# Self-attention units of a fused transformer block: SP instead of ACT issues the transfers of the negated maxima's rows

## The chip, the core and the metric

The kernel runs on one core of a Trainium2 chip. TensorE (PE) multiplies matrices, VectorE (DVE), ScalarE (ACT) and GpSimd (POOL) work elementwise, and SyncE (SP) issues transfers. Each engine takes its own instructions in their written order and waits on semaphores where it needs another's work. SP and ACT can both issue transfers (DMAs); each has a hardware queue of its own, named q1 (SP) and q10 (ACT) in the profile. The metric is the device time of one execution in microseconds, lower is better.

## The reference

The input `x` is (2, 1024, 256). It passes a layer norm, then a block of self-attention (16 heads of 64), cross-attention to 77 context tokens and a gated feed-forward part, each after a conditioned layer norm and with a residual; after that comes a quantised feed-forward part. What the change touches is the softmax of the self-attention:

```python
scores = jnp.einsum('bhqd,bhkd->bhqk', q, k) / math.sqrt(DH)
attn = jax.nn.softmax(scores, axis=-1)
out = jnp.einsum('bhqk,bhkd->bhqd', attn, v)
```

## The kernel before

**Units.** Self-attention is cut into 16 units (`UNITS`), numbered g = 0 to 15: one batch and one pair of heads each, all 1024 tokens. Heads of a unit are h = 0 and 1. A unit's operands lie in `head_operands` (`HB`), which has two buffers that the units take in turn (`g % 2`).

**What a unit does.** PE projects queries and keys (steps `q`, `k`, L810); ACT and DVE split them into a high and a low half (`qk_pairs`, L1178 and L1786). SP then copies them by six transfers, three for each head, into `head_operands` (`restack`, L676). PE forms the scores once to find their row maxima (steps `max`, L831; DVE reduces them, L1801, and negates the joined maxima, L1812). A step `row` turns the 128 x 8 negated maxima of a head: PE transposes them (L840), ACT copies them to `neg_max_rows` (L1189), and a transfer of 2 KB puts them as one row into `head_operands` (L1191), in part QM. There a row of ones in part KL meets it, so that the second pass over the scores (steps `scores`, L869 and L870, 16 chunks a unit, 8 for each head) comes out with the maximum already subtracted. ACT takes the exponential (L1207), POOL or DVE the part that 16 bits lose (`rest`, L1533 and L1824), and PE multiplies with the values (L892 to L894).

**Order.** The tuple `SELF_UNIT` writes out the steps of a unit. It reaches into the next one: steps with a first number of 1 belong to unit g+1. In a unit's order the steps `q`, `k` of unit g+1 stand near the front; `("row", 0, 1)`, the row of this unit's head 1, stands ahead of `scores` 7; `scores` 8, the first chunk of head 1, is the first that reads it; `("row", 1, 0)`, the row of the next unit's head 0, stands near the end, ahead of `scores` 15. `scores` 16 of the tuple is the first chunk of the next unit and reads that row.

All engines walk the same list `STEPS`; SELF_LAGS moves some kinds of steps by a few places on single engines. SP has no lags: it takes the list in order and acts only on the steps that are transfers: the restack at the last `k` of a unit, and weight loads.

Four places set the waits of PE here, `heads` being counted by the restack's transfers and `rows` by the row's:

```python
pe.wait_ge(s.heads[h], 16 * a.restack_dmas * (g + 1) + CREDIT)   # L827, first max step of a head
...
pe.wait_ge(s.negmax, CREDIT + 2 * g + what[1] + 1)               # L839, row step
...
pe.wait_ge(s.rows[h], 16 * (g + 1) + CREDIT)                     # L863, first scores chunk of a head
```

Of the kernel before, what the change touches and what calls it, by code (L numbers as in the profile page):

```python
# [25 lines left out]
H, DH = 16, 64  # L26
# [3 lines left out]
TPB = S // P  # L30
# [10 lines left out]
CREDIT = 2  # L41
# [12 lines left out]
QS, QM, KH, KL = range(4)  # L54
# [339 lines left out]
def build(nc, x, cond, ctx_in, w, out):  # L394
    AT = [Attention(0, "self", S), Attention(1, "cross", CTX)]
# [5 lines left out]
    with es:  # L401
# [14 lines left out]
        HB = sb("head_operands", [P, 2, 2, 4, S], F16)  # L416
# [211 lines left out]
        @block.sync  # L628
        def _(sp):
            def load(dst, name, rows, semaphore):  # L630
                sp.dma_start(dst.rearrange("p (k n) -> p k n", k=rows),
                             w[name].rearrange("(k p) n -> p k n", p=P)).then_inc(semaphore, 16)

            def load_x(i):
                t = NT // 4
                sp.dma_start(xr[:, t * i:t * i + t, :],
                             x.rearrange("b (t p) d -> p (b t) d", p=P)[:, t * i:t * i + t, :]).then_inc(x_loaded[i], 16)

            load_x(0)
            load_x(1)  # L640
            for i, n in enumerate(("attn1_wq", "attn1_wk", "attn1_wv")):
                load(raw[:, i, :], n, KC, w_loaded[i])
            load_x(2)
            load_x(3)
            for i in (1, 2):
                sp.dma_start(nw[:, i, :, :], w[f"norm{i + 1}_w"].rearrange("(k p) n -> p k n", p=P)).then_inc(small_loaded, 16)
                sp.dma_start(nbr[:, i, :], w[f"norm{i + 1}_b"].partition_broadcast(B)).then_inc(small_loaded, 16)
            sp.dma_start(cst, ctx_in.rearrange("b s d -> s b d")).then_inc(small_loaded, 16)
            sp.dma_start(fbr[:, :], w["ff_b1"].rearrange("(c p) -> c p", p=P)).then_inc(small_loaded, 16)
            for i, n in enumerate(("attn1_bo", "attn2_bo", "ff_b2", "ffn_b2")):  # L650
                sp.dma_start(bias[:, i, :], w[n].partition_broadcast(P)).then_inc(small_loaded, 16)
            load(raw[:, 3, :], "attn1_wo", FC, w_loaded[3])

            def restack(ai, g):

                a, s, par = AT[ai], AT[ai].sem, g % 2
                sp.wait_ge(s.qk, a.qk_items * (g + 1))
                if ai == 1 and g < 2:
                    sp.wait_ge(AT[0].sem.scores, AT[0].chunks * (UNITS - 1 + g))
                if ai == 1 and g >= 2:  # L660
                    sp.wait_ge(s.scores, a.chunks * (g - 1))
                for h in range(2):
                    if ai == 1:
                        sp.wait_ge(s.heads[h], 16 * a.restack_dmas * g + CREDIT)
                    rows, n = slice(h * DH, (h + 1) * DH), a.keys
                    hb = HB[:, par, h, :, :]
                    moves = [(hb[0:DH, QS:QM + 1, :], queries(a, g, 0)[rows, :].unsqueeze(1).to_broadcast([DH, 2, S]))]
                    if ai == 0:
                        moves += [(hb[0:DH, KH:KL + 1, :], ST[rows, K_HI:K_LO + 1, :]),
                                  (hb[DH:P, QS:KH + 1:KH - QS, :], ST[rows, Q_LO:K_HI + 1, :])]  # L670
                    else:
                        moves += [(hb[0:DH, KH:KL + 1, 0:n], STk[rows, par, :, 0:n]),
                                  (hb[DH:P, QS, :], queries(a, g, 1)[rows, :]),
                                  (hb[DH:P, KH, 0:n], keys(a, g, 0)[rows, 0:n])]
                    for dst, src in moves:
                        sp.dma_start(dst, src).then_inc(s.heads[h], 16)  # L676

            def after_split(n):

                sp.wait_ge(split_done, n + 1)  # L680
                if n == 4:
                    load(stage[:, 0, :], "attn2_wv", KC, stage_loaded[0])
                elif n == 5:
                    load(stage[:, 1, :], "attn2_wo", FC, stage_loaded[1])
                elif n == 7:
                    for i in range(2):
                        sp.dma_start(stage[:, i, :], w["ff_w1"][i * P:(i + 1) * P, :]).then_inc(stage_loaded[i], 16)
                elif n == 8:
                    load(stage[:, 0, :], "ff_w2", FC, stage_loaded[0])
                elif n == 9:  # L690
                    load(stage[:, 1, :], "ffn_w1", FC, stage_loaded[1])
                elif n == 10:
                    load(stage[:, 0, :], "ffn_w2", KC, stage_loaded[0])

            for a in AT:
                for semaphore in a.sem.heads:
                    sp.sem_inc(semaphore, CREDIT)
            for st in STEPS:
                if st.kind == "item" and st.what == AT[st.ai].restacked:
                    restack(st.ai, st.g)  # L700
                elif st.kind == "split" and st.c > 3:
                    after_split(st.c)
                elif st.kind == "setup" and st.what == "columns":
                    sp.wait_ge(ctx_T, 1)
                    sp.wait_ge(emb_rows, 4)
                    load(stage[:, 0, :], "attn2_wq", KC, stage_loaded[0])
                    load(stage[:, 1, :], "attn2_wk", KC, stage_loaded[1])
            s = AT[1].sem
            sp.wait_ge(s.scores, AT[1].chunks * (UNITS - 1))
            sp.wait_ge(s.rows[1], 16 * UNITS + CREDIT)  # L710
            sp.dma_start(xs, x.rearrange("b (t p) d -> p (b t) d", p=P)).then_inc(x_again, 16)
            sp.wait_ge(s.o, CREDIT + 2 * UNITS)
            sp.dma_start(fb1, w["ffn_b1"].partition_broadcast(P)).then_inc(b1_loaded, 16)
            after_split(10)

            o = out.rearrange("b (t p) d -> p (b t) d", p=P)
            for i in range(NT):
                sp.wait_ge(out_ready, i + 1)
                sp.dma_start(o[:, i, :], outb[:, i % 2, :]).then_inc(finished[i % 2], 16)
            for f in finished:  # L720
                sp.wait_ge(f, 16 * (NT // 2))
# [400 lines left out]
        def _(act):  # L1122
# [40 lines left out]
            def item(ai, g, what, m, n_item):  # L1163
# [4 lines left out]
                if kind in ("q", "k"):  # L1168

                    n = g if ai == 0 else g - 1  # L1170
                    for h in range(2):
                        if ai == 1 and g < 2:
                            act.wait_ge(AT[0].sem.heads[h], 16 * AT[0].restack_dmas * UNITS + CREDIT)
                        elif n > 0:
                            act.wait_ge(s.heads[h], 16 * a.restack_dmas * n + CREDIT)
                    wid = HALF if kind == "q" or ai == 0 else CTX
                    dst = (queries if kind == "q" else keys)(a, g, 0)
                    A(dst[:, what[1] * HALF:what[1] * HALF + wid], m[:, 0:wid],  # L1178
                      ACT.Copy, scale=1 / WS).then_inc(s.qk_hi, 1)
                elif kind == "v":  # L1180
                    n = a.v_tiles
                    A(VB[0:a.ks, par, what[1] * n:(what[1] + 1) * n, :, DH:2 * DH],
                      m[0:a.ks, 0:n * P].rearrange("p (t h d) -> p t h d", h=2, d=DH),
                      ACT.Copy, scale=1 / WS).then_inc(s.v_hi, 1)
                elif kind == "row":
                    if ai == 1 and g == 0:
                        act.wait_ge(AT[0].sem.rows[what[1]], 16 * UNITS + CREDIT)
                    act.wait_ge(s.rows[what[1]], 16 * g + CREDIT)
                    A(nmT[:, what[1], :], m[0:TPB, 0:P], ACT.Copy).then_inc(s.row, 1)  # L1189
                    act.wait_ge(s.row, CREDIT + 2 * g + what[1] + 1)  # L1190
                    act.dma_start(HB[DH:DH + 1, par, what[1], QM, :].rearrange("a (t q) -> a t q", t=TPB),  # L1191
                                  nmT[:, what[1], :]).then_inc(s.rows[what[1]], 16)
                else:
                    batch, hp = 2 * ai + g // NP, g % NP
                    if batch and hp % 4 == 0:
                        act.wait_ge(proj_done, (2 * (batch - 1) + hp // 4 + 1) * TPB)
                    A(OT[:, hp, 0, what[1] * HALF:(what[1] + 1) * HALF], m[:, :], ACT.Copy).then_inc(s.o_hi, 1)
# [966 lines left out]
```

## Time and profile before

| | |
|---|---|
| time, median of 3 runs | 1213.71 us (1213.38 to 1216.46) |
| profiled execution, time | 1215.54 us |
| profiled execution, span | 1213.7 us |
| PE busy | 1115.4 us (92%) |
| DVE, POOL, ACT busy | 860.0 (71%), 694.3 (57%), 593.2 us (49%) |
| queue q1 (SP's), packets and data | 40413, 60.91 MB |
| queue q10 (ACT's), packets and data | 1304, 0.66 MB |

Busy times leave out waits and the issuing of transfers. The self units take the stretch from about 60 to 800 us. A unit's period there is some 47 us.

### The profile page before, as it was taken

The numbers are of one execution on the slowest core, as the hardware profiler recorded it, in microseconds if no ns is written. First come the engines' busy times: TensorE is split into PE (matmuls) and PEld (weight loads), VectorE is DVE, ScalarE is ACT, GpSimd is POOL, SyncE is SP. The second block draws the span as 40 slices with busy tenths as digits, with TensorE's granted clock in tenths as the row PEclk, the third lists the DMA queues.
The fourth block names the chain that finished last, engine by engine and source line by source line (L and its number), as shares of the span: only waits on it lengthen the run. The fifth ranks groups of instructions, "written<-read, shape, count | busy, mean of one in ns | idle before, by whom it ended". The sixth has DMA issues, their size and how long they took to land.

```text
span 1213.7 us, 30639 instructions
## 1 busy us (share of the span) xinstructions
PE 1115.4 (92%) x12732; PEld 730.1 (60%) x12739; DVE 860.0 (71%) x1685; ACT 593.2 (49%) x855; POOL 694.3 (57%) x641
## 2 busy tenths in 40 slices
PE   4789999999999999999999999898899979999996
PEld 1246666666656666657656666566566656756664
DVE  5567767667667567678676576858867876786876
ACT  3345445544454444544444445544544444257677
POOL 5656866756665667677675656345635643533433
PEclk9799999999999999999999999999999999999998
DMA  8240220220220201202202203122533343000001
GB/s 283 53 122 2 54 50 6 54 54 2 54 45 11 54 17 38 54 2 54 54 2 54 54 2 88 50 44 61 138 72 81 63 126 123 1 1 9 15 14 35
DMA packets 41854, 63.52 MB, mean 52 GB/s; under 512 B 11459, under 2 KB 22383, under 8 KB 41461
## 3 DMA queue, kind: packets, MB, share of 16 engines
q1 hardware_dynamic: 40413, 60.91, 19.9%
q8 instruction: 101, 1.65, 0.6%
q10 hardware_dynamic: 1304, 0.66, 0.2%
q14 instruction: 36, 0.29, 0.1%
HBM read 20.63 MB, written 2.10 MB: 19 GB/s over the span
## 4 chain that ended last, share of the span: by engine, by line
PE 65%; DVE 17%; DMA 5%; ACT 5%; issue 4%; SPq 3%; POOL 1%; DVEq 0%; ACTq 0%
PE outs L810 9%; PE scores L869 7%; PE scores L870 7%; PE mixed L831 7%; PE scores L931 5%; PE outs L787 4%; DVE maxes L1801 4%; PE outs L894 4%; PE outs L892 4%; PE outs L893 4%; PE outs L945 3%; PE outs L820 3%; SPq L676 3%; DVE exps_rest L1824 2%; DMA head_operands<-ctx_keys 2%
## 5 line engine op out<-in xcount | busy, mean ns | idle before, releaser
L1533 POOL TENSOR_TENSOR exps_rest<-exps 128x1024 f16<-128x1024 f32 (+1 forms) x297 | 512.7, 1732 | 313.9 <-ACT exps L1207 312.9
L1207 ACT ACTIVATE exps<-scores 128x1024 f32<-128x1024 f32 (+1 forms) x320 | 296.8, 937 | 262.9 <-PE scores L870 251.3
L1801 DVE TENSOR_REDUCE maxes<-mixed 128x1 f32<-128x512 f32 x512 | 334.4, 683 | 93.6 <-PE mixed L831 89.4
L892 PE MATMUL outs<-values,exps 128*128 128x65 f16 (+1 forms) x2176 | 226.8, 193 | 1.7 <-POOL exps_rest L1533 1.7
L893 PE MATMUL outs<-values,exps 128*128 128x64 f16 (+1 forms) x2176 | 226.8, 192 | 0.0
L894 PE MATMUL outs<-values,exps_rest 128*128 128x65 f16 (+1 forms) x2176 | 226.6, 194 | 0.0
L869 PE MATMUL scores<-head_operands 128*128 128x512 f16 (+1 forms) x576 | 218.4, 379 | 7.2 <-DMA head_operands<-neg_max_rows 6.8
L870 PE MATMUL scores<-head_operands 128*128 128x512 f16 (+1 forms) x576 | 218.2, 379 | 0.0
L893 PEld LDWEIGHTS outs<-values,exps 128*128 128x128 bf16 (+1 forms) x2176 | 200.4, 98 | 25.7
L892 PEld LDWEIGHTS outs<-values,exps 128*128 128x128 bf16 (+1 forms) x2176 | 201.5, 98 | 23.7 <-POOL exps_rest L1533 2.5
L894 PEld LDWEIGHTS outs<-values,exps_rest 128*128 128x128 f16 (+1 forms) x2176 | 200.4, 97 | 0.0
L831 PE MATMUL mixed<-head_operands 128*128 128x512 f16 x512 | 180.0, 388 | 18.2 <-DVE maxes L1801 9.8
L810 PE MATMUL outs<-hT,weights 128*128 128x512 f16 x492 | 123.7, 389 | 3.8 <-DVE qk_pairs L1786 2.4
L1786 DVE SCALAR_TENSOR_TENSOR qk_pairs<-outs,qk_pairs 128x512 f16<-128x512 f32 x82 | 56.4, 688 | 85.1 <-ACT qk_pairs L1178 85.1
L831 PEld LDWEIGHTS mixed<-head_operands 128*128 128x128 f16 x512 | 48.9, 97 | 80.4 <-DVE maxes L1801 36.4
L787 PE MATMUL outs<-weights,attn_outT 128*128 128x256 f16 x744 | 91.2, 273 | 0.1
L869 PEld LDWEIGHTS scores<-head_operands 128*128 128x128 f16 (+1 forms) x576 | 57.5, 100 | 50.9 <-issue 7.0
L870 PEld LDWEIGHTS scores<-head_operands 128*128 128x128 f16 (+1 forms) x576 | 57.7, 100 | 49.8
L931 PE MATMUL scores<-hT,weights 128*128 128x512 f16 x384 | 86.8, 379 | 0.0
L1178 ACT ACTIVATE qk_pairs<-outs 128x512 f16<-128x512 f32 x82 | 49.0, 597 | 76.1 <-PE outs L810 76.1
L810 PEld LDWEIGHTS outs<-hT,weights 128*128 128x128 f16 x492 | 45.6, 100 | 60.8 <-DVE attn_outT L1817 8.7
L787 PEld LDWEIGHTS outs<-weights,attn_outT 128*128 128x128 f16 x744 | 70.1, 98 | 11.0 <-DVE residual L1846 0.3
(200 smaller groups left out, 1590.5 us busy)
## 6 DMA issues: line engine op xcount, KB each, us to landing
head_operands<-qk_pairs SPq DMA_DIRECT2D x128, 256.0 KB, 4.5
head_operands<-qk_pairs SPq DMA_DIRECT2D x32, 128.0 KB, 2.5
stage<-in_L_xcond_ff_w_dram SPq DMA_DIRECT2D x3, 1024.0 KB, 5.3
residual<-in_x_dram SPq DMA_DIRECT2D x4, 512.0 KB, 9.8
stage<-in_L_ffn_w_dram SPq DMA_DIRECT2D x2, 1024.0 KB, 5.0
head_operands<-in_x_dram SPq DMA_DIRECT2D x1, 2048.0 KB, 9.3
out_dram<-out_tile SPq DMA_DIRECT2D x16, 128.0 KB, 1.7
attn_outT<-in_L_xcond_attn_wq_dram SPq DMA_DIRECT2D x1, 1024.0 KB, 8.3
```

The lines of the kernel that those rows point to most:

```text
L787: last = mm(ITEM[bank][:, 0:D], OT[:, c, xh, t * P:(t + 1) * P], W[:, 3, wh, c * D:(c + 1) * D], start=(n_ == 0 and c == 4 * half), stop=( ...
L810: last = mm(m[:, 0:rhs.shape[-1]], W[:, 0 if kind == "q" else 1, wh, wc[c]], rhs, start=(n_ == 0 and c == 0), stop=(n_ == 2 and c == KC - 1))
L831: last = mm(m[:, :], hb[:, QS, t * P:(t + 1) * P], hb[:, KH, kh * HALF:(kh + 1) * HALF], start=True, stop=True)
L869: mm(o, kb[:, KH, :], hb[:, QS, :], start=True, stop=False)
L870: last = mm(o, kb[:, KL, :], hb[:, QM, :], start=False, stop=True)
L892: mm(o, eb[:, sl], vb[:, DH:VW], start=(kt == 0 and q == 0), stop=False, skip_group_check=True)
L893: mm(o[:, 0:DH], eb[:, sl], vb[:, 0:DH], start=False, stop=False, skip_group_check=True)
L894: last = mm(o, R[0:a.ks, slot, sl], vb[:, DH:VW], start=False, stop=(kt == a.kt - 1), skip_group_check=True)
L931: last = mm(SP_[f % 2][:, half * HALF:(half + 1) * HALF], WU[:, wh, k, half * F + f * P:half * F + (f + 1) * P], hT[:, xh, k, tc * HALF:(t ...
L1207: A(E[0:a.ks, c % RING, 0:n], SP_[c % 2][0:a.ks, 0:n], ACT.Exp, scale=SCALE).then_inc(s.exps, 1)
L1533: G.tensor_tensor(R[0:a.ks, c % RING, 0:n], e, e.bitcast(BF16).rearrange("p (n two) -> p n two", two=2)[:, :, 1], ALU.subtract).then_inc(s ...
L1801: V.tensor_reduce(mx[:, h, t, kh:kh + 1], m[:, :], AX_X, ALU.max).then_inc(s.maxed, 1)
```

## The change

The steps `row` of the self units no longer issue their transfer on ACT. SP issues it, at the place that the step has in the list of steps. The copy on ACT (L1189), its waits and the semaphores stay. Rows of cross-attention stay with ACT. There are 32 such transfers, two a unit.

```diff
@@ -675,6 +675,13 @@
+            def row_out(g, h):
+
+                s = AT[0].sem
+                sp.wait_ge(s.row, CREDIT + 2 * g + h + 1)
+                sp.dma_start(HB[DH:DH + 1, g % 2, h, QM, :].rearrange("a (t q) -> a t q", t=TPB),
+                             nmT[:, h, :]).then_inc(s.rows[h], 16)
+
@@ -698,6 +705,8 @@
                 if st.kind == "item" and st.what == AT[st.ai].restacked:
                     restack(st.ai, st.g)
+                elif st.kind == "item" and st.ai == 0 and st.what[0] == "row":
+                    row_out(st.g, st.what[1])
@@ -1187,6 +1196,8 @@
                     A(nmT[:, what[1], :], m[0:TPB, 0:P], ACT.Copy).then_inc(s.row, 1)
+                    if ai == 0:
+                        return
                     act.wait_ge(s.row, CREDIT + 2 * g + what[1] + 1)
                     act.dma_start(HB[DH:DH + 1, par, what[1], QM, :].rearrange("a (t q) -> a t q", t=TPB),
                                   nmT[:, what[1], :]).then_inc(s.rows[what[1]], 16)
```

On SP, in the middle of the self units, the program before has one restack behind the other; each begins at the row that waits for `self_qk`, which counts DVE's low halves of queries and keys:

```order
L676 DMA head_operands<-qk_pairs 64x2x1024 [waits self_qk]
L676 DMA head_operands<-qk_pairs 64x2048
L676 DMA head_operands<-qk_pairs 64x2x1024 x2
L676 DMA head_operands<-qk_pairs 64x2048
L676 DMA head_operands<-qk_pairs 64x2x1024 [waits self_qk]
```

Changed, two rows' transfers stand between two restacks. The first, behind the six transfers of the restack for unit g+1, is the row of unit g's head 1; the second is the row of unit g+1's head 0:

```order
L676 DMA head_operands<-qk_pairs 64x2x1024 [waits self_qk]
L676 DMA head_operands<-qk_pairs 64x2048
L676 DMA head_operands<-qk_pairs 64x2x1024 x2
L676 DMA head_operands<-qk_pairs 64x2048
L676 DMA head_operands<-qk_pairs 64x2x1024
L682 DMA head_operands<-neg_max_rows 1x8x128 [waits self_row] x2
```

So each row's transfer is now in SP's queue, and the one of head 1 is issued after the whole restack.

On ACT, in unit 1, the piece of the program before around a row of head 1 (the first L1191 below) and a row of head 0 (the second) reads:

```order
L1189 ACTIVATE neg_max_rows<-mixed 8x128
L1191 DMA head_operands<-neg_max_rows 1x8x128
L1182 ACTIVATE values<-outs 128x8x64
...
L1189 ACTIVATE neg_max_rows<-mixed 8x128
L1191 DMA head_operands<-neg_max_rows 1x8x128
L1207 ACTIVATE exps<-scores 128x1024
```

In the changed program the two L1191 rows are gone from it and the rest stands in the same order. At the end of the self units, in unit 15, SP's rows of the changed program are these; the `ctx_keys` and `qk_pairs` transfers are the restack of the first cross unit:

```order
L682 DMA head_operands<-neg_max_rows 1x8x128
L676 DMA head_operands<-qk_pairs 64x2x1024
L676 DMA head_operands<-ctx_keys 64x2x77
L676 DMA head_operands<-qk_pairs 64x1024
L676 DMA head_operands<-ctx_keys 64x77
L676 DMA head_operands<-qk_pairs 64x2x1024
L676 DMA head_operands<-ctx_keys 64x2x77
L676 DMA head_operands<-qk_pairs 64x1024
L676 DMA head_operands<-ctx_keys 64x77
L682 DMA head_operands<-neg_max_rows 1x8x128
```

The last of them is the row of unit 15's head 1, now behind the eight transfers of that restack.

## Rows read from the trace of the kernel before

**Rows 1.** Page, chain that ended last, share of the span by engine (q: its sequencer).

```profile
PE 65%; DVE 17%; DMA 5%; ACT 5%; issue 4%; SPq 3%; POOL 1%; DVEq 0%; ACTq 0%
```

**Rows 2.** Stretches; busy us of PE, PEld, DVE, ACT, POOL; then granted clock, DMA share, GB/s.

```profile
86.00:92.00 6.00, 3.93 (x65) 2.85 (x66) 3.13 (x6) 1.70 (x4) 2.12 (x2) 1.00 0.44 98
100.00:740.00 640.00, 615.52 (x7989) 398.84 (x7986) 439.69 (x778) 302.25 (x380) 422.26 (x256) 1.00 0.16 36
```

**Rows 3.** PE's waits from 91 to 741 us: us in total, times, longest.

```profile
PE mixed L840 <- DVE neg_max L1812: 7.1, 11, 0.7
...
PE scores L869 <- DMA head_operands<-neg_max_rows: 0.3, 1, 0.3
```

**Rows 4.** Timeline of ACT, unit 5: start us, us, instruction, idle time before and releaser.

```profile
313.16 0.63 ACTq L1191 DMA_DIRECT2D head_operands<-neg_max_rows  x1
314.20 0.60 ACT L1182 ACTIVATE values<-outs 128x512 f16<-128x512 f32 x1 [1.07 <-PE outs L820]
...
335.58 0.63 ACTq L1191 DMA_DIRECT2D head_operands<-neg_max_rows  x1
336.76 1.03 ACT L1207 ACTIVATE exps<-scores 128x1024 f32<-128x1024 f32 x1 [1.21 <-PE scores L870]
...
339.76 1.02 ACT L1207 ACTIVATE exps<-scores 128x1024 f32<-128x1024 f32 x1 [0.27 <-PE scores L870]
```

**Rows 5.** Timeline of SP from 300 to 340 us.

```profile
310.13 5.78 SPq L676 DMA_DIRECT2D head_operands<-qk_pairs  x6
```

**Rows 6.** Restack in unit 5, its sixth transfer: duration ns, start us, landing after.

```profile
L676 SPq DMA_DIRECT2D head_operands<-qk_pairs x1: 1112/1112/1112, 314.8 to 314.8; - x1
...
DMA to landing us min/median/max: 4.8/4.8/4.8
```

**Rows 7.** Timeline of PE, unit 5: the first matmul of `scores` 8.

```profile
317.49 0.38 PE L869 MATMUL scores<-head_operands 128*128 128x512 f16 x1
```

**Rows 8.** DMA queues from 315.4 to 315.9 us: packets, MB, share of 16 engines.

```profile
q1 hardware_dynamic: 88, 0.16, 100.9%
q10 hardware_dynamic: 16, 0.00, 2.7%
```

**Rows 9.** DMA queues from 315.9 to 319 us.

```profile
q1 hardware_dynamic: 281, 0.61, 87.2%
```

**Rows 10.** DMA queues from 336.8 to 337 us.

```profile
q10 hardware_dynamic: 16, 0.00, 6.1%
```

**Rows 11.** Two transfers in a row of a cross unit's restack; landing of both.

```profile
L676 SPq DMA_DIRECT2D head_operands<-qk_pairs x1: 690/690/690, 866.2 to 866.2; - x1
L676 SPq DMA_DIRECT2D head_operands<-ctx_keys x1: 602/602/602, 867.0 to 867.0; - x1
...
DMA to landing us min/median/max: 1.9/2.2/2.4
```

**Rows 12.** Restack in unit 1, its fifth and sixth transfer.

```profile
L676 SPq DMA_DIRECT2D head_operands<-qk_pairs x2: 1082/1155/1228, 132.2 to 133.5; - x2
...
DMA to landing us min/median/max: 4.8/4.9/4.9
```

**Rows 13.** Timeline of PE, unit 1, first matmul of `scores` 8.

```profile
136.35 0.38 PE L869 MATMUL scores<-head_operands 128*128 128x512 f16 x1
```

**Rows 14.** Restack in unit 14, its sixth transfer.

```profile
L676 SPq DMA_DIRECT2D head_operands<-qk_pairs x1: 1506/1506/1506, 737.7 to 737.7; - x1
...
DMA to landing us min/median/max: 5.2/5.2/5.2
```

**Rows 15.** Timeline of PE, unit 14, first matmul of `scores` 8.

```profile
741.37 0.38 PE L869 MATMUL scores<-head_operands 128*128 128x512 f16 x1
```

**Rows 16.** Timeline of SP, unit 15, last transfer of the first cross restack.

```profile
790.69 0.60 SPq L676 DMA_DIRECT2D head_operands<-ctx_keys  x1
```

**Rows 17.** Timeline of PE, unit 15, first matmul of `scores` 8.

```profile
790.41 0.38 PE L869 MATMUL scores<-head_operands 128*128 128x512 f16 x1
```

**Rows 18.** Timeline of PE, unit 0, first matmul of `scores` 8.

```profile
89.61 0.38 PE L869 MATMUL scores<-head_operands 128*128 128x512 f16 x1 [1.93 <-DMA head_operands<-neg_max_rows]
```

## The prediction

> **What bounds the kernel now.** I read the chain of work that ended last first: 65% of it is PE, 5% ACT, and ACT's sequencer, which issues the rows' transfers, has 0% [rows 1]. Then the busy times by stretch: from 100 to 740 us, 14 of the self units, PE is busy for 615.5 of 640 us at the full clock, ACT for 302 [rows 2]. So a self unit takes as long as PE's own instructions, and a pause that is added to PE comes out at the end unless one of the old pauses shrinks for it. Those old pauses, by the table of PE's waits, are small: the largest group is the wait of the `row` steps for DVE's negated maxima, 7.1 us in 11 times. The wait in question, that of `scores` for a row's transfer, stands there with 0.3 us, once [rows 3]. The transfer is hidden today. Unit 0 is the exception: there PE waits 1.93 us for the row of head 1 [rows 18].
>
> **What the change removes.** ACT loses 32 issues of 0.63 us, 20 us of its queue. Behind the row of head 1 the next work on ACT had waited 1.07 us for PE, behind the row of head 0 it had waited 1.21 us for PE [rows 4]. So the issue ends before the next operand is there, at both kinds of row. I count a gain of nothing; the cover is ACT's wait for PE. If ACT were the later one at each row, all 20 us could come back; that is the bound on this side.
>
> **What it adds on SP.** SP issues 32 transfers more; I take ACT's 0.63 us for each, since no row shows this one on SP. For the row of a unit's head 0 SP has nothing else to do: after the restack at 310.13 its timeline shows nothing up to 340 [rows 5]. The row of head 0 was issued at 335.58, and its 16 packets went out within 336.8 to 337.0, about 1.4 us later [rows 4, 10]. The exponentials of the chunk that reads it start at 339.76 on ACT, straight behind its scores, whose four matmuls take about 0.9 us (an estimate from their spacing of 0.22 us), so PE reaches them at about 338.7 [rows 4]. The slack is some 1.5 us, and a semaphore's way from ACT to SP is a small part of that. All 16 rows of head 0 cost nothing.
>
> **What it adds for the row of head 1.** Here SP is not free, and its queue isn't empty. Take unit 5. ACT issues the row at 313.16. SP issues the six transfers of the restack for unit 6 from 310.13 to 315.91 [rows 4, 5]. Changed, the row's transfer can't be issued before 315.9, 2.8 us later than now, and it then stands in q1 behind 1.5 MB (six times 256 KB). What does that queue do?
>
> The trace shows it for the present. With the restack in flight the row's 16 packets in q10 went out between 315.4 and 315.9, at most 2.7 us behind their issue; q1 moved 88 packets in the same half microsecond and had 281 more to move up to 319 [rows 8, 9]. The row passed the restack because it had a queue of its own. Inside q1 order rules: a small transfer of context keys behind a larger one, issued at 867.0 and 866.2, landed at 868.9 and 868.6 [rows 11], so the small one came 0.3 us behind the large one. The sixth transfer of unit 5's restack, issued at 314.8, landed 4.8 us later, at 319.6 [rows 6]. So the row lands at 319.6 + 0.3 = 319.9; its own issue by SP, done by about 316.5, lies beside this. I let the 0.3 stand for PE's waking as well.
>
> Weighed against the Trainium skill, page "DMA: Bandwidth & Descriptors", section "Queues, rings and completion order": each DMA engine takes turns, packet by packet, between the queues that hold work for it, and consumes what one queue holds in order. The 16 packets of q10 between those of q1 agree with the first half, the two landings of the cross restack with the second. By this rule the sum is the one below. The section "Issuing engines are not separate DMA queues" of the same page speaks for a smaller loss: transfers of all issuing engines interleave on the same DMA engines, and a second issuer saves only its issue time. By it the row would lose its later issue and nothing else, the 17 us of the second rival.
>
> When does PE need the row? In unit 5 the first matmul of `scores` 8 starts at 317.49 without idle time before it [rows 7]. It would start at 319.9: PE stands still for 2.4 us. Behind it in PE's queue stand the maxima of the next unit, the values of chunk 7 and everything later. DVE, ACT and POOL live on what PE delivers and are late with it; nothing of theirs ends later than PE now does, so nothing gives the pause back. The restack of the next unit starts from PE's projections and moves with them, so every unit has the same race.
>
> The same reckoning for the others: unit 1 has 133.5 + 4.8 = 138.3 (the sixth of its two transfers shown, the shorter landing) against 136.35, 1.95 us [rows 12, 13]; unit 14, the last of this pattern, 737.7 + 5.2 = 742.9 against 741.37, 1.5 us [rows 14, 15]. Over the 14 units 1 to 14 the differences lie between 1.3 and 2.7 us and add up to 27.0. With 0.3 us each, 4.2, that makes **31.2 us**.
>
> Unit 15: SP is through with the eight transfers of the first cross restack at 790.69 + 0.60 = 791.3 [rows 16]. A small transfer takes 1.9 us to land [rows 11], so the row is there at 793.2, and PE wants it at 790.41 [rows 17]: **2.8 us**. Unit 0: SP has finished its restack before that row is ready, and PE already waits; a further 0.7 us at most, counted as nothing.
>
> **The sum.** 31.2 + 2.8 = 34.0 us. The profiled execution took 1215.54 us (span 1213.7), which gives 1249.5; it lies 1.8 us above the median of the runs, 1213.71, so the median should come to about **1248 us**. The one unknown is when a small transfer lands behind a full q1. From below: as in a quiet queue, 1.4 us after SP is free, 317.3 in unit 5, ahead of PE's need, so no loss. From above: as long after its issue as the restack's own sixth transfer, 4.8 us, so 320.8; 0.9 us more a unit, 13 us in all, 1260. I take the value between, since it comes from the nearest row, a small transfer behind a large one in the same queue.
>
> **Rivals.**
> 1. *The row overtakes the restack in q1, and nothing is lost.* Place: `scores` 8 of units 1 to 14. It decides if the row lands within 1.5 us of SP's sixth issue (317.4 in unit 5). Unit 15 keeps its 2.8 us, unit 0 wins up to 1.5: 1215 to 1217, no change or barely. For it: the row took 1.4 us in quiet. Against: the order in q1 [rows 11].
> 2. *It queues packet by packet*, as q10 and q1 do now: it moves 2.7 us behind its later issue, 318.6 in unit 5, with 0.3 us 318.9, a loss of 1.4. About 1.0 us less a unit than the forecast, 14 units with unit 15 give 17 us: 1231. Against it stands the same row as against the first.
> 3. *It waits the full latency of a loaded queue*, 320.8: 1260.
> 4. *The clock falls in the new pauses.* Half speed for as long as a pause of 2.2 us lasts would lose 1.1 us more, 15 us in 14 units: 1263. Against: unit 0's pause of 1.93 us lies in a stretch at the full clock [rows 2, 18].
> 5. *Faster: ACT was late at the rows after all*, and its 20 us come back, 1194. It decides only if ACT's issue ended after PE's delivery; it ended 0.4 us or more before it at both rows [rows 4].
>
> **How the numbers follow.** Forecast 0.74, its own range 1241 to 1255 (0.5 us either way a unit); first rival 0.06, second 0.08, third 0.06, fourth 0.04, fifth 0.02. The range runs from the second rival to the third, 1230 to 1261, and leaves out about 0.15. Within 0.3% (3.6 us, about what a measurement of this kernel can tell) lies the first rival, 0.06; faster the fifth, 0.02; slower all others, 0.92.
>
> **What would show it.** In the new profile PE's wait of L869 for the rows' transfer should stand near 31 us in 14 times from 91 us to the end of unit 14, 1.6 to 3.1 us each. SP's timeline should show the row directly behind the sixth restack transfer. q10 should hold 512 packets less (32 transfers of 16), and ACT's waits for PE should grow by about what PE loses, with none of its work done earlier. The row of head 0 must not appear among the waits of PE. The prediction is wrong if PE's wait there stays under 1 us a unit (the row passes), or if a pause at `scores` 8 shows and other pauses of PE in the unit shrink by as much.

## Result and the profile after

The changed kernel takes 1252.85 us (median of 5 runs, 1243.06 to 1256.28), the one before 1213.71 us. The ratio is 1.031, 95% interval 1.028 to 1.034. The forecast was 1248 us, slower.

The profiled execution is the shortest of the five, 1243.06 us with a span of 1241.3. PE's waits from 91 us to the end of unit 14 (us in total, times, longest), the answer to [rows 3]:

```profile
PE scores L878 <- DMA head_operands<-neg_max_rows: 23.5, 14, 2.5
PE mixed L849 <- DVE neg_max L1823: 7.1, 11, 0.7
```

The wait for the row has grown from 0.3 us, once, to 23.5 us in 14 times; the wait beside it has kept its 7.1 us to the digit. Of PE's other waits there only one of 0.5 us is gone (for POOL's `rest`), so nothing gave the pauses back. (L878 is the old L869, L849 the old L840, L682 the old L1191.) Unit 5 shows one of the pauses. On SP's timeline the row's transfer follows the restack without a gap, where [rows 5] had the restack alone:

```profile
316.53 5.87 SPq L676 DMA_DIRECT2D head_operands<-qk_pairs  x6
322.45 1.02 SPq L682 DMA_DIRECT2D head_operands<-neg_max_rows  x1
```

ACT's timeline has the row ready 2.9 us earlier: its copy ends at 319.52, 3.0 us behind the restack's start, as before. The exponential of the chunk that needs it then waits 5.26 us:

```profile
319.25 0.27 ACT L1198 ACTIVATE neg_max_rows<-mixed 8x128 f16<-8x128 f32 x1 [1.21 <-PE mixed L849]
320.59 0.60 ACT L1191 ACTIVATE values<-outs 128x512 f16<-128x512 f32 x1 [1.07 <-PE outs L829]
...
327.74 1.02 ACT L1218 ACTIVATE exps<-scores 128x1024 f32<-128x1024 f32 x1 [5.26 <-PE scores L879]
```

The 1.07 us that ACT waits for PE in front of its next work is the same as in [rows 4], although the issue ahead of it is gone: ACT gained nothing. On PE's timeline stand the pauses of units 1, 5 and 15, where [rows 7, 13, 17] had no idle time:

```profile
136.52 0.38 PE L878 MATMUL scores<-head_operands 128*128 128x512 f16 x1 [1.81 <-DMA head_operands<-neg_max_rows]
...
326.46 0.38 PE L878 MATMUL scores<-head_operands 128*128 128x512 f16 x1 [2.42 <-DMA head_operands<-neg_max_rows]
...
820.43 0.38 PE L878 MATMUL scores<-head_operands 128*128 128x512 f16 x1 [2.81 <-DMA head_operands<-neg_max_rows]
```

The queues, in the page's third part, have exchanged 512 packets:

```profile
q1 hardware_dynamic: 40925, 60.97, 19.5%
...
q10 hardware_dynamic: 792, 0.60, 0.1%
```

Something else is new. Busy times by stretch (PE, PEld, DVE, ACT, POOL; then granted clock, DMA share, GB/s) show the clock at its lower level, 1.2 of 2.4 GHz, right behind the pauses of unit 5 and unit 7, where the kernel before had the full clock from 62 to 1186 us:

```profile
100.00:326.00 226.00, 207.18 (x2696) 132.06 (x2693) 149.60 (x260) 106.23 (x138) 146.94 (x88) 1.00 0.16 37
...
327.20:330.50 3.30, 3.30 (x25) 2.48 (x24) 1.29 (x2) 1.02 (x1) 1.66 (x1) 0.50 0.02 5
...
426.20:429.40 3.20, 3.11 (x12) 1.50 (x13) 0.78 (x2) 1.02 (x1) 0.11 (x1) 0.50 0.00 0
```

Four pauses before that (units 1 to 4) brought no fall. Of its other falls behind 62 us one stands in unit 0, at 85 us, behind a pause of 2.3 us for the restack (PE's 1.93 us for the row of head 1 [rows 18] are gone there, and this wait has grown from 0.9 to 2.3), and two stand behind the self units, at 843 and 884 us. The five runs agree with a share of the clock: the shortest, 1243.06 us, has a mean clock of 0.986, the others (1250.39 to 1256.28) 0.971 to 0.978.

### The profile page after: what moved, and what is told of

Same layout as the page of the kernel before. It is cut to its first block, busy times and chain, and to the rows that moved or that the text cites. A ratio compares the mean times of both kernels' runs of the same rounds, so it can differ in the third digit from the quotient of the medians.

```text
span 1241.3 us, 30646 instructions
## 1 busy us (share of the span) xinstructions
PE 1120.6 (90%) x12739; PEld 733.3 (59%) x12739; DVE 860.0 (69%) x1685; ACT 593.3 (48%) x855; POOL 694.3 (56%) x641
## 4 chain that ended last, share of the span: by engine, by line
PE 58%; DVE 17%; SPq 8%; DMA 7%; ACT 5%; issue 4%; POOL 1%; DVEq 0%; ACTq 0%
PE outs L819 8%; SPq L676 8%; PE scores L878 7%; PE scores L879 6%; PE mixed L840 5%; DMA head_operands<-neg_max_rows 5%; PE scores L940 5%; PE outs L796 4%; DVE maxes L1812 4%; PE outs L954 3%; PE outs L903 3%; PE outs L901 3%; PE outs L902 3%; DVE exps_rest L1835 2%; PE outs L829 2%
## 5 line engine op out<-in xcount | busy, mean ns | idle before, releaser
L878 PE MATMUL scores<-head_operands 128*128 128x512 f16 (+1 forms) x576 | 220.4, 383 | 30.6 <-DMA head_operands<-neg_max_rows 30.3
L840 PE MATMUL mixed<-head_operands 128*128 128x512 f16 x512 | 181.4, 391 | 20.7 <-DVE maxes L1812 9.8
L878 PEld LDWEIGHTS scores<-head_operands 128*128 128x128 f16 (+1 forms) x576 | 58.0, 101 | 75.5 <-issue 32.7
L840 PEld LDWEIGHTS mixed<-head_operands 128*128 128x128 f16 x512 | 49.1, 98 | 83.5 <-DVE maxes L1812 36.4
```

The lines of the kernel that those rows point to most:

```text
L840: last = mm(m[:, :], hb[:, QS, t * P:(t + 1) * P], hb[:, KH, kh * HALF:(kh + 1) * HALF], start=True, stop=True)
L878: mm(o, kb[:, KH, :], hb[:, QS, :], start=True, stop=False)
```

## Experiments

Times are medians; each ratio is to the kernel before on the same chip.

### Which row costs it

Two kernels send only one head's rows through SP.

```diff
-                elif st.kind == "item" and st.ai == 0 and st.what[0] == "row":
+                elif st.kind == "item" and st.ai == 0 and st.what == ("row", 1):
...
-                    if ai == 0:
+                    if ai == 0 and what[1] == 1:
                         return
```

> Only the rows of head 1 go to SP; the rows of head 0 stay with ACT. Theory (the loss is the row of head 1, stuck behind the six restack transfers): the whole loss is here, 1250 to 1256 us, pauses of PE at the first scores chunk of head 1 of about 23 us in 14 units. Rival (SP or q1 is slower for every row): about half the loss, near 1233.

> Only the rows of head 0 go to SP. Theory: nothing is lost, 1211 to 1217 us, since SP is idle at that place and the row has 1.5 us of slack. Rival (SP or q1 is slower for every row): near 1233. If ACT's queue time were worth something, under 1210.

Head 1 alone: 1249.82 us, ratio 1.029 (1.026 to 1.032), PE's wait for rows from 91 to 775 us:

```profile
PE scores L878 <- DMA head_operands<-neg_max_rows: 26.1, 14, 3.4
```

Its time lies 0.2 us below what was expected. Head 0 alone: 1212.85 us, ratio 0.999 (0.997 to 1.001). The whole loss is the row of head 1; sixteen transfers of SP in an idle place cost nothing, and the ACT time that they free is worth nothing.

### How many transfers stand ahead

Three kernels leave all rows on SP and put the row of head 1 behind three, four or five of the restack's six transfers; the edit of the one with three is shown.

```diff
                     for dst, src in moves:
                         sp.dma_start(dst, src).then_inc(s.heads[h], 16)
+                    if h == 0 and (ai, g) != (0, 0) and ai * UNITS + g <= UNITS:
+                        row_out(ai * UNITS + g - 1, 1)
...
-                elif st.kind == "item" and st.ai == 0 and st.what[0] == "row":
+                elif st.kind == "item" and st.ai == 0 and st.what == ("row", 0):
```

> All rows on SP as in the change, but the row of head 1 is issued between the third and the fourth transfer of the restack, so that three transfers and not six are ahead of it. Theory (place in SP's order): SP is free for it at about 312.1 of the old unit 5, issues it when it is ready at 313.1, and it lands with the rest of the first three, at about 316.4, ahead of 317.5: 1211 to 1218 us, and no pause. Rival (q1 is a slow way for a small transfer whatever stands ahead): pauses of 1 us and more stay, over 1230. The second half of the restack comes about 1.7 us later; it is needed only near the end of the unit.

> As the version with the row between the heads, but four of the restack's six transfers stand ahead of the row of head 1. If the row lands with the transfers that were issued before it, it lands with the fourth, 6.7 to 7.1 us after the restack's start, just ahead of PE's need at about 7.2: 1211 to 1218 us, pauses of 0 to 0.4 us. If only the time of issue counts (3.6 us from issue to landing, as in the kernel before), the same: this one sets the point from which a loss begins.

> Five of the six transfers ahead of the row of head 1. If the row lands with the transfers issued before it, it lands with the fifth, 8.0 to 8.5 us after the restack's start, and each of 14 units pauses 0.9 to 1.2 us: 13 to 17 us, some more by the clock, 1227 to 1236 us. If it passed them, as 1.4 us in a quiet queue, no loss, 1211 to 1218.

| ahead of the row | time, us | ratio | 95% interval |
|---|---|---|---|
| three | 1211.76 | 0.996 | 0.995 to 0.998 |
| four | 1215.07 | 1.000 | 0.998 to 1.003 |
| five | 1227.69 | 1.011 | 1.007 to 1.015 |
| six (the change) | 1252.85 | 1.031 | 1.028 to 1.034 |

Unit 5 with three ahead, on SP's timeline and PE's: the row is issued at 311.89, 3.0 us behind the restack's start, and PE starts at 316.23 without a pause.

```profile
308.88 1.99 SPq L676 DMA_DIRECT2D head_operands<-qk_pairs  x3
311.89 0.69 SPq L684 DMA_DIRECT2D head_operands<-neg_max_rows  x1
312.64 2.34 SPq L676 DMA_DIRECT2D head_operands<-qk_pairs  x3
```

```profile
316.23 0.38 PE L880 MATMUL scores<-head_operands 128*128 128x512 f16 x1
```

With five ahead the row goes out 5.0 us behind the restack's start, and PE pauses, here and in eleven other units:

```profile
313.30 4.61 SPq L678 DMA_DIRECT2D head_operands<-qk_pairs  x5
318.34 0.70 SPq L684 DMA_DIRECT2D head_operands<-neg_max_rows  x1
```

```profile
322.35 0.38 PE L880 MATMUL scores<-head_operands 128*128 128x512 f16 x1 [1.54 <-DMA head_operands<-neg_max_rows]
```

PE's wait for rows from 91 to 775 us, with three, four and five ahead:

```profile
PE scores L880 <- DMA head_operands<-neg_max_rows: 1.5, 1, 1.5
...
PE scores L880 <- DMA head_operands<-neg_max_rows: 1.1, 1, 1.1
...
PE scores L880 <- DMA head_operands<-neg_max_rows: 11.2, 12, 1.5
```

All three times came out inside what was expected; the pauses with five ahead are 11.2 us in 12 units, where 13 to 17 in 14 had been expected. (The 3.6 us from issue to landing that the expectation for four ahead takes from the kernel before stand in no row of it; there the row's packets were out 2.7 us after the issue [rows 4, 8].) The loss is set by the place in SP's order, begins between four and five transfers, and q1 as such is no slow way for this transfer.

### Late, but in ACT's own queue

The kernel before, with the row of head 1 issued behind the next exponential in units 1 to 14.

```diff
+                    if ai == 0 and what[1] == 1 and 0 < g < UNITS - 1:
+                        late.append(g)
+                        return
                     act.wait_ge(s.row, CREDIT + 2 * g + what[1] + 1)
...
                 A(E[0:a.ks, c % RING, 0:n], SP_[c % 2][0:a.ks, 0:n], ACT.Exp, scale=SCALE).then_inc(s.exps, 1)
+                if late:
+                    v, r = late.pop(), AT[0].sem
+                    act.wait_ge(s.exps, CREDIT + a.chunks * g + c + 1)
+                    act.wait_ge(r.row, CREDIT + 2 * v + 2)
+                    act.dma_start(HB[DH:DH + 1, v % 2, 1, QM, :].rearrange("a (t q) -> a t q", t=TPB),
+                                  nmT[:, 1, :]).then_inc(r.rows[1], 16)
```

> The kernel before, in units 1 to 14 ACT issues the row of head 1 later, behind the next exponential, at about the moment at which SP issues it in the change, but into its own queue q10, where nothing stands ahead of it. If the late issue alone makes the loss: pauses as in the change, about 1.7 us in each of 14 units, 1242 to 1256 us. If standing behind the restack in q1 makes it: the row takes its turn between the restack's packets and lands within about 2.5 us, 318.6 of the old unit 5, pauses of 1 us, near 1227. If q10 passes the restack as in a quiet queue, 1.7 us: hardly any pause, 1214 to 1220.

It took 1245.8 us, ratio 1.026 (1.022 to 1.030). The order within q1 plays no part here, and still the loss is nearly that of the change. PE's wait for rows, 91 to 775 us:

```profile
PE scores L869 <- DMA head_operands<-neg_max_rows: 26.8, 14, 3.0
```

In unit 5 the restack starts on SP at 317.35, ACT issues the row at 323.33:

```profile
317.35 5.81 SPq L676 DMA_DIRECT2D head_operands<-qk_pairs  x6
```

```profile
323.33 0.63 ACTq L1217 DMA_DIRECT2D head_operands<-neg_max_rows  x1
```

The queues from 323.3 to 325.5 us, and from 325.5 to 326.1:

```profile
q1 hardware_dynamic: 194, 0.46, 97.9%
```

```profile
q1 hardware_dynamic: 53, 0.08, 42.8%
q10 hardware_dynamic: 16, 0.00, 2.2%
```

For 2.2 us behind the issue q10 moved no packet while q1 moved 194; the 16 packets came out among the last 53 of q1. In a quiet stretch the same transfer had needed 1.4 us [rows 10]. This silence alone decides nothing, since the kernel before has it too: its row of unit 5, issued at 313.16, is not among the packets from 313.1 to 315.4 us either:

```profile
q1 hardware_dynamic: 197, 0.43, 92.1%
```

What decides between a fixed time behind the issue and the traffic ahead is unit 8. There ACT issues 0.48 us later against the restack's start (465.79 on SP, 472.25 on ACT), and PE starts as early as in unit 5, 9.59 and 9.49 us behind that start:

```profile
326.84 0.38 PE L869 MATMUL scores<-head_operands 128*128 128x512 f16 x1 [1.98 <-DMA head_operands<-neg_max_rows]
...
475.38 0.38 PE L869 MATMUL scores<-head_operands 128*128 128x512 f16 x1 [1.61 <-DMA head_operands<-neg_max_rows]
```

Units 9 to 11 have the later issue as well; in units 8 to 11 PE starts 9.55 us (median) behind the restack's start, in the ten others 9.49. So the row came with the end of the traffic issued ahead of it, not a fixed time behind its own issue.

This run and the version with three transfers ahead separate the two things that the change does. There the row stands in q1 but is issued at the old moment, 3.0 us behind the restack's start, and nothing is lost; here it is alone in q10 but issued 6.0 us behind, and nearly the whole loss is there.

### The clock's share

The change with eight matmuls more ahead of each wait for a row of head 1; the next scores overwrite their results.

```diff
+                hb = HB[:, par, h, :, half * HALF:(half + 1) * HALF]
+                if ai == 0 and h == 1 and c % (2 * a.groups) == 0:
+                    for i in range(8):
+                        mm(SP_[c % 2][0:a.ks, (i % 2) * HALF:(i % 2 + 1) * HALF], HB[:, par, h, KH, 0:a.ks],
+                           hb[:, QS, :], start=True, stop=True)
                 if c % (2 * a.groups) == 0:
                     pe.wait_ge(s.rows[h], 16 * (g + 1) + CREDIT)
-                hb = HB[:, par, h, :, half * HALF:(half + 1) * HALF]
```

> The change, and ahead of PE's wait for the row of head 1 eight matmuls of 128x512 more in each unit (about 1.7 us), whose results the next scores overwrite. They fill the pause and add no path where the pause is longer than 1.7 us; in the few units with pauses of 0.7 to 0.9 us they add up to 1 us each. Theory (some 10 us of the change's loss are the clock at its lower level after pauses): 1240 to 1246 us, a mean clock back at about 0.988 and a spread like that of the kernel before. Rival (the clock has no share, the loss is the pauses alone): as the change or up to 4 us above, 1250 to 1257.

> The change as it is, for the comparison on the same chip: 1248 to 1256 us, a mean clock of 0.971 to 0.986, and the longer runs those with the lower clock if the clock has a share; no relation if it has none.

With more work on the engine that bounds it, the kernel became faster: 1244.07 us, ratio 1.025 (1.021 to 1.028), against 1252.49 for the change on the same chip, 1.032 (1.029 to 1.034). The mean clock of five of its six runs was 0.985 to 0.990 (the sixth, the longest with 1253.16 us, had 0.977), that of the change 0.973 to 0.978 in all. Among the change's five runs here the longer ones are not those with the lower clock, as had been expected: the longest, 1257.25 us, has 0.978. By stretch, self units and most of the rest: with filled pauses the clock stays at its full level,

```profile
62.00:1025.00 963.00, 904.63 (x11306) 591.79 (x11305) 658.72 (x1299) 444.12 (x635) 572.17 (x407) 1.00 0.21 48
```

and in the change's second profile it falls in the middle of the units:

```profile
478.00:482.00 4.00, 3.36 (x16) 1.72 (x17) 1.03 (x3) 1.02 (x1) 0.00 (x0) 0.57 0.00 0
724.00:728.00 4.00, 3.79 (x23) 2.17 (x24) 1.29 (x2) 1.02 (x1) 0.79 (x1) 0.57 0.00 0
```

The first of these stretches follows the longest pause; the matmul behind it takes 0.58 us in place of 0.38:

```profile
478.64 0.58 PE L878 MATMUL scores<-head_operands 128*128 128x512 f16 x1 [3.12 <-DMA head_operands<-neg_max_rows]
```

PE's waits for rows from 91 to 775 us, in that profile and with filled pauses:

```profile
PE scores L878 <- DMA head_operands<-neg_max_rows: 26.3, 14, 3.1
```

```profile
PE scores L882 <- DMA head_operands<-neg_max_rows: 5.9, 6, 1.7
```

With filled pauses the 112 matmuls added there take about 24 us (0.22 us apart); so PE loses some 30 us to waits and filling, 3.6 more than the change loses to waits, and the kernel is 8.4 us faster all the same. An estimate of the clock's share of the change's loss is thus 8 to 12 us of 39. That filling wins time and brings the clock back is measured; where the time comes back is open in part. From SP's restack in unit 1 to that in unit 14 the two profiled executions take 634.0 us (the change) and 632.8, and the other 6.2 us between their spans of 1250.0 and 1242.6 lie ahead of this stretch and behind it. The change's profile has falls there in unit 0, behind the pause of unit 15 and later (the first at 850.5 us). The kernel before has later ones too, at 1186 and 1196 us, so how far they hang on the pauses isn't shown.

## Why the prediction was right, and where its steps were not

**The sign, the place and the time were right.** The pause stands at `scores` 8, in units 1 to 14 and 15, and only there; the rows of head 0 cost nothing, ACT's freed time brings nothing, and no other wait of PE in units 1 to 14 shrank by more than 0.5 us. Unit 15 measured 2.81 us against 2.8 worked out, unit 5 2.42 against 2.4.

**The pauses were sized too large, the clock was left out.** The term of 31.2 us for the 14 units measured 23.5 us in one profile and 26.3 in the other: a unit's row landed with the restack's last transfers and not 0.3 us behind them (in 8 of the 14 units PE started before the sixth transfer had landed), and in unit 1, for one, the pause was 1.81 us and not 2.2. The sum was kept near the measurement by what it lacked, the lower clock, 8 to 12 us by the estimate above. That two errors of opposite sign nearly cancel is luck; the sign and the place are not. The clock had been weighed as the fourth rival, in place of the forecast; it came on top of it, and not in every pause. The evidence used against it, unit 0's 1.93 us at the full clock, was one pause; of the 14 new ones most bring no fall either, and some do, other ones in other runs.

**One step was wrong in its reason.** "The row passed the restack because it had a queue of its own": the late issue on ACT refutes it. In the kernel before the row passed the two transfers that SP issued after it, and of those issued ahead of it only part of the fourth, which landed at 317.2 us while the row's packets were out by 315.9 [rows 8]. What the change loses is the moment of issue, 2.9 us later than the row is ready, and the whole restack is then ahead of it in whichever queue. The order in q1 that the forecast names is there, but it is not what costs the time.

This is close to the second rival's mechanism, and to the rule of the Trainium skill (page "DMA: Bandwidth & Descriptors", section "Issuing engines are not separate DMA queues") that transfers of all issuers share the same DMA engines. The rival's price of 17 us was too low: I had taken 2.7 us until the packets move, and 0.3 behind that, while PE started 4.0 us after the issue in the change (322.45 to 326.46) and 3.5 after the late issue on ACT. It also left out unit 15: 14 units at 1.0 us less than the forecast are 17.2 us, and 2.8 come on top.

Turns packet by packet between queues, as the Trainium skill has them (page "DMA: Bandwidth & Descriptors", section "Queues, rings and completion order"), are neither refuted nor borne out by the late row: its packets went between the last ones of q1, and the 2.2 us of silence ahead of them are no longer than in the kernel before. So the forecast's mechanism (order in q1) and the second rival's (lateness) come to nearly the same time here, and the experiment on ACT, with the version that has three transfers ahead, decides for lateness.

**What stays open.** Why a transfer in q10 moves no packet for 2.2 us under the restack, and then passes so little of what was issued before it in q1, is not shown by these traces. The version with three transfers ahead is 0.4% faster than the kernel before; its profile doesn't say clearly from where, and it is the best version measured.

## What to carry to other kernels

Before a transfer moves to another issuing engine, write down the moment at which it is ready and what that engine's queue is doing then; a small urgent transfer goes ahead of a bulk one, or into its middle, and not behind it. A second issuing engine bought the moment of issue here, worth 31 us by the late issue on ACT, and hardly any overtaking. A pause on the engine that bounds a kernel can cost more than its length, as here, where the clock fell behind some of them; filling pauses of about 2 us with idle matmuls won back 8 us.

## What was not expected of the hardware

A 2 KB transfer that is alone in its queue moved no packet for 2.2 us behind its issue while another queue worked off the restack, whether it was issued 3.0 us behind the restack's start (kernel before) or 6.0 us (late issue on ACT). And the granted clock went to 0.50 behind some of PE's pauses of 2 to 3 us and not behind others: it fell behind 2.42 us in one unit, and stayed at 1.00 over four pauses before it, the first of them 1.81 us.
